# A recommendation tower on one core: an early order for tiles 1 to 3, three scanned tables instead of four, and products that nothing reads in TensorE's waits

**Profiler page.** One profiled execution on the slowest core, in us unless ns is written; L12 is line 12 of the kernel. 1 busy time (PEld: TensorE's weight loads), 2 busy tenths in 40 slices (PEclk: granted clock), 3 DMA queues, 4 the chain that ended last, 5 costly groups with the idle time before them and its releaser, 6 DMA issues.

```text
span 186.1 us, 2502 instructions
## 1 busy us (share of the span) xinstructions
PE 140.8 (76%) x906; PEld 105.7 (57%) x906; DVE 123.1 (66%) x220; ACT 57.4 (31%) x120; POOL 110.7 (60%) x110
## 2 busy tenths in 40 slices
PE   0843125996006991999749999998999899999795
PEld 0411013763004670868446787686777768779684
DVE  3799985568819799658974665699969656324000
ACT  3899402023000310042203322412431242242342
POOL 2778777878777787777877787788778300000000
PEclk9999999999755897599987999999999999999999
DMA  6999999999999999999994931780420100000000
GB/s 186 347 376 386 370 381 364 321 305 371 379 377 376 356 337 374 377 310 321 384 346 111 366 87 29 260 261 14 88 62 14 21 7 0 0 0 0 4 0 0
DMA packets 19984, 40.32 MB, mean 217 GB/s; under 512 B 4804, under 2 KB 8036, under 8 KB 19972
## 3 DMA queue, kind: packets, MB, share of 16 engines
q1 hardware_dynamic: 16256, 36.56, 57.2%
q0 software_dynamic: 3392, 3.48, 7.0%
q10 hardware_dynamic: 324, 0.13, 0.3%
HBM read 39.97 MB, written 0.18 MB: 216 GB/s over the span
## 4 chain that ended last, share of the span: by engine, by line
PE 50%; POOL 19%; DVE 16%; issue 7%; DMA 4%; ACT 3%
POOL gathered L452 19%; PE ps_h1b L879 10%; DVE scan_parts L667 8%; PE ps_h L905 8%; PE ps_h1a L879 6%; PE ps_look L836 4%; PE ps_s L905 4%; DMA gathered<-in_tbl,index 3%; DVE onehot L590 3%; PE ps_look L821 3%; PE ps_h1a L1021 2%; PE ps_left L867 2%; PE ps_s L844 2%; PE ps_right L867 1%; DMA index<-in_ids_rows 1%
## 5 line engine op out<-in xcount | busy, mean ns | idle before, releaser
L452 POOL DMA_INDIRECT gathered<-in_tbl,index x106 | 110.5, 1043 | 35.2 <-issue 32.0
L667 DVE TENSOR_REDUCE scan_parts<-rows 128x11 f32<-128x704 f32 x36 | 30.0, 878 | 1.4 <-DMA rows<-in_scan_tables 1.1
L879 PE MATMUL ps_h1b<-z,W_sb 128*128 128x256 f32 x104 | 28.6, 423 | 0.0
L608 DVE SCALAR_TENSOR_TENSOR picked<-row_all,ids_sb,ps_look 128x512 bf16<-128x512 uint8 x24 | 17.3, 745 | 13.7 <-PE ps_look L821 13.6
L879 PE MATMUL ps_h1a<-z,W_sb 128*128 128x256 f32 x104 | 24.8, 391 | 1.6 <-issue 1.5
L879 PEld LDWEIGHTS ps_h1b<-z,W_sb 128*128 128x128 f32 x104 | 22.1, 217 | 3.4
L879 PEld LDWEIGHTS ps_h1a<-z,W_sb 128*128 128x128 f32 x104 | 20.1, 195 | 5.0 <-issue 2.3
L821 PE MATMUL ps_look<-onehot,sum_parts 128*32 128x256 bf16 x192 | 9.2, 298 | 10.2 <-DVE sum_parts L585 10.2
L729 DVE TENSOR_REDUCE sum_parts<-rows 128x8 f32<-128x512 f32 (+1 forms) x23 | 15.9, 742 | 1.4 <-DMA rows<-in_small_tables 1.4
L905 PE MATMUL ps_h<-h,W_sb 128*128 128x256 f32 x56 | 15.6, 428 | 0.0
L836 PE MATMUL ps_look<-scan_onehot,scan_parts 128*99 128x256 bf16 x57 | 8.2, 293 | 8.4 <-DVE scan_parts L585 7.3
(11 more groups left out here) (110 smaller groups left out, 177.4 us busy)
## 6 DMA issues: line engine op xcount, KB each, us to landing
rows<-in_scan_tables SPq DMA_DIRECT2D x36, 352.0 KB, 13.1
block_all<-blocks_dram SPq DMA_DIRECT2D x14, 768.0 KB, 12.1
rows<-in_small_tables SPq DMA_DIRECT2D x11, 320.0 KB, 5.9
rows<-in_small_tables SPq DMA_DIRECT2D x12, 256.0 KB, 6.5
gathered<-in_tbl,index POOLq DMA_INDIRECT x106, 2.4
row_all<-row_dram SPq DMA_DIRECT2D x28, 48.0 KB
W_sb<-in_W SPq DMA_DIRECT2D x4, 256.0 KB, 13.4
keys_all<-keys_dram SPq DMA_DIRECT2D x3, 192.0 KB, 7.5
```

The lines of the kernel that those rows point to most:

```text
L452: pool.indirect_dma_start(gathered[:, b, n, :], None, tables[GATHERED[f]], bass.IndirectOffsetOnAxis(index[:, t * TILE_CHUNKS + c, f:f + 1 ...
L608: dve.scalar_tensor_tensor(picked[:, b, 2 * i:2 * i + 2, :].rearrange("p q n -> p (q n)"), row_all[:, b, 2 * i:2 * i + 2, :].rearrange("p ...
L667: dve.tensor_reduce(scan_parts[:, s, first:first + PIECE_ROWS], scan_rows[s % 2][:, k * PIECE_ROWS * DIM:(k + 1) * PIECE_ROWS * DIM].rearr ...
L879: last = pe.matmul(ps_first(t, n), W1_sb[:, k, n * P:(n + 1) * P], z[:, t % 2, k, :], start=(k == 0), stop=(k == KT - 1))
```

**Old kernel.**

| what | value |
|---|---|
| time, median of 3 | 188.06 us |
| the profiled execution | 187.88 us, span 186.1 us |
| busy: PE, DVE, ACT, POOL | 140.8, 123.1, 57.4, 110.7 us |
| chain that ended last | PE 50%, POOL 19%, DVE 16%, issue 7%, DMA 4%, ACT 3% |
| gathers (L452) | 106, mean 1043 ns, 0.3 us between them |
| table sums (L667) | 36, mean 878 ns |

**Task.**

```python
e = jnp.stack([tbl_f[ids[:, f]] for f in range(32)], axis=1)   # written out in the reference
s = jnp.sum(e, axis=-1)
z = s[:, ROW] * s[:, COL]                                       # all pairs i < j
h = jnp.concatenate([z, dense_ctx], axis=1)
h = jnp.maximum(h @ W_top1 + b_top1, 0.0)
h = jnp.maximum(h @ W_top2 + b_top2, 0.0)
y = h @ W_top3
```

**Patch.** Three tables are scanned, from tiles 2, 3 and 4; the rest of the rows are gathered (114 gathers for 106). Steps 0 to 2 follow a new order, `early_step`, on TensorE, with matching orders on ScalarE and VectorE: the first half of tile t+1's first layer, and tile t's whole second and third layers, stand ahead of tile t+1's gathered sums. The third layer of tiles 0 to 2 is two products on TensorE instead of a weighted sum on VectorE and one product. PSUM places of tile 0's first layer now hold for tiles 0 to 3. The load of the second scanned table is issued after that of tile 3's blocks. `keep_busy` writes products that nothing reads into PSUM places that are overwritten later.

```diff
-SCANNED = GATHERED[:-5:-1]
-FIRST_TILE = [2, 2, 3, 6]
+SCANNED = GATHERED[:-4:-1]
+FIRST_TILE = [2, 3, 4]
+EARLY = 3
-PLAN = {0: (8, 2, 4), 1: (4, 2, 4), 2: (3, 0, 0), 3: (0, 0, 4), 4: (2, 0, 3)}
+PLAN = [(0, 7, 2, 0), (3, 2, 2, 2), (4, 3, 2, 0)]
...
-            if t == 0:
+            if t <= EARLY:
                 return (ps_h1[0][:, 0:TB], ps_h1[1][:, 0:TB], ps_h2[:, 0:TB], ps_s[:, TB:2 * TB])[n]
...
             load_scanned(0)
-            load_scanned(1)
...
             load_blocks(3)
+            load_scanned(1)
...
+            for t in range(EARLY):
+                onehot_at, gather_at, split_at, end_at = PLAN[t]
                 build_onehot(t + 2)
                 if SCANS[t + 1]:
                     build_scan_onehot(t + 1)
+                sum_pieces(onehot_at)
+                pick_scan_rows(t + 1)
+                pick_rows(t + 2, 0)
+                pick_rows(t + 2, 1)
+                multiply_pairs(t + 1, 0)
+                pick_rows(t + 2, 2)
+                sum_pieces(gather_at)
+                sum_gathered(t + 1, 0)
+                split_gathered(t + 1)
+                sum_pieces(split_at)
+                multiply_pairs(t + 1, 1)
+                sum_pieces(end_at)
...
+            def third_layer_units(t):
...
+                for k in range(NT2):
+                    pe.wait_ge(h2_ready, t * NT2 + k + 1)
+                    last = pe.matmul(ps_y, W3_sb[:, k:k + 1], h2[:, k, :], start=(k == 0), stop=(k == NT2 - 1))
+                last.then_inc(y_in_psum, 1)
...
+            def early_step(t):
+
+                pe.wait_ge(h1_ready, (t + 1) * KT)
+                look_up_scanned(t + 1)
+                sums_of_small(t + 1)
+                pe.wait_ge(onehot_built, t + 2)
+                look_up(t + 2, 0)
+                look_up(t + 2, 1)
+                pair_factors(t + 1, 0)
...
+                second_layer_part(t, 0)
+                look_up(t + 2, 2)
+                second_layer_part(t, 1)
+                wait_first_half(t + 1)
+                first_layer_part(t + 1, 0, (0, 1))
+                first_layer_part(t + 1, 1, (0, 1))
+                third_layer_units(t)
+
+                pe.wait_ge(y_copied, t + 1)
+                first_layer_part(t + 1, 2, (0, 1))
+                keep_busy(ps_s[:, 0:TB], sel_pair[:, 0, 0, :], sums_t[:, :], 30 if t == 0 else 10)
+                sums_of_others(t + 1)
+                pair_factors(t + 1, 1)
+                first_layer_part(t + 1, 3, (0, 1))
+                pe.wait_ge(z_ready, t * 3 + 6)
+                first_layer_part(t + 1, 0, (2, 3))
+                first_layer_part(t + 1, 1, (2, 3)).then_inc(h1_in_psum, 1)
+                first_layer_part(t + 1, 2, (2, 3))
+                first_layer_part(t + 1, 3, (2, 3)).then_inc(h1_in_psum, 1)
...
+            def keep_busy(ps, weights, moving, count):
+
+                for _ in range(count):
+                    pe.matmul(ps, weights, moving, start=True, stop=True)
+
+            def keep_first(count):
+                keep_busy(ps_h2[:, 0:TB], onehot[:, 0, 0, 0:P], onehot[:, 0, 1, :], count)
...
             look_up_first(1)
+            pe.wait_ge(rows_copied, LOOKS - 1)
+            keep_first(30)
             look_up_first(2)
+            keep_first(8)
...
             sums_of_small(0)
+            keep_first(4)
...
             pair_factors(0, 0)
+            keep_first(12)
...
-            pe.wait_ge(h1_ready, KT)
-            second_layer(0)
-            for t in range(1, TILES - 2):
+            for t in range(EARLY):
+                early_step(t)
+            second_layer(EARLY)
+            for t in range(EARLY + 1, TILES - 2):
                 first_layer(t)
                 second_layer(t)
```

More of the change, by code:

```diff
@@ L102 @@
 LOOK_ORDER = [(t, False, i) for t in range(2) for i in range(LOOKS)]
[L103 to L107, removed]
+for step in range(TILES - 1):
+    LOOK_ORDER += [(step + 1, True, j) for j in range(scan_banks(step + 1))]
+    LOOK_ORDER += [(step + 2, False, i) for i in range(LOOKS if step + 2 < TILES else 0)]
 LOOK_NUMBER = {look: n for n, look in enumerate(LOOK_ORDER)}
@@ L513, in _ @@
             act.wait_ge(bias_in, 32)
-            for t in range(TILES - 2):
+            for t in range(EARLY):
                 first_units(t, 0)
-                if t >= 1:
+                first_units(t, 1)
+                copy_sums(2 * t + 3, small_sums)
+                copy_right(t + 1, 0)
+                second_units(t, 0)
+                second_units(t, 1)
+                copy_results(t, t + 1)
+                copy_sums(2 * t + 4, other_sums)
+                copy_right(t + 1, 1)
+            for t in range(EARLY, TILES - 2):
+                first_units(t, 0)
+                if t > EARLY:
                     copy_results(t - 1, t)
@@ L560, in _ @@
             copy_right_chunk(1)
-            act.wait_ge(h2_total_ready, t)
+            act.wait_ge(h2_total_ready, t - EARLY)
             second_units_chunk(0, 0)
@@ L678, in _, with sum_pieces @@
             summed = [0]
-            def sum_pieces(t, place):
-                for _ in range(PLAN[t][place] if t in PLAN else 0):
+            def sum_pieces(count):
+                for _ in range(count):
                     s, k = divmod(summed[0], PIECES)
@@ L707, in weigh_units @@
                                   ).then_inc(h2_scaled_ready, 1)
-                dve.wait_ge(h2_scaled_ready, t + 1)
+                dve.wait_ge(h2_scaled_ready, t + 1 - EARLY)
                 dve.scalar_tensor_tensor(h2_total[:, :], h2[:, 1, :], W3_sb[:, 1:2], h2_scaled[:, :],
@@ L760, in _ @@
             pick_rows(1, 2)
-            for t in range(TILES - 2):
+            for t in range(EARLY):
+                onehot_at, gather_at, split_at, end_at = PLAN[t]
                 build_onehot(t + 2)
-                if t >= 1:
-                    weigh_units(t - 1)
                 if SCANS[t + 1]:
                     build_scan_onehot(t + 1)
-                sum_pieces(t, 0)
+                sum_pieces(onehot_at)
[10 more added lines that the diff above has]
+                sum_pieces(end_at)
+            for t in range(EARLY, TILES - 2):
+                build_onehot(t + 2)
+                if t > EARLY:
+                    weigh_units(t - 1)
+                build_scan_onehot(t + 1)
                 pick_scan_rows(t + 1)
@@ L771, in _ @@
                 split_gathered(t + 1)
-                sum_pieces(t, 1)
                 pick_rows(t + 2, 0)
@@ L777, in _ @@
                 multiply_pairs(t + 1, 1)
-                sum_pieces(t, 2)
             t, b = LAST, 1
@@ L869, in pair_factors @@
                 last.then_inc(pairs_in_psum, 1)
+            def third_layer_units(t):
+                if t >= 1:
+                    pe.wait_ge(y_copied, t)
+                for k in range(NT2):
+                    pe.wait_ge(h2_ready, t * NT2 + k + 1)
+                    last = pe.matmul(ps_y, W3_sb[:, k:k + 1], h2[:, k, :], start=(k == 0), stop=(k == NT2 - 1))
+                last.then_inc(y_in_psum, 1)
             def third_layer(t, ps=ps_y):
-                pe.wait_ge(h2_total_ready, t + 1)
+                pe.wait_ge(h2_total_ready, t + 1 - EARLY)
                 if t >= 1:
@@ L890, in first_layer @@
                     if n == KT - 1:
-                        if t >= 1:
-                            third_layer(t - 1)
+                        third_layer(t - 1)
                         look_up_scanned(t + 1)
@@ L907, in second_layer_part @@
                 last.then_inc(h2_in_psum, 1)
+            def early_step(t):
[6 more added lines that the diff above has]
+                pair_factors(t + 1, 0)
+                if t == 0:
+                    pe.wait_ge(weights_in, 32)
+                second_layer_part(t, 0)
[16 more added lines that the diff above has]
+                first_layer_part(t + 1, 3, (2, 3)).then_inc(h1_in_psum, 1)
             def second_layer(t):
+                if t == EARLY:
+                    pe.wait_ge(h1_ready, (t + 1) * KT)
+                    look_up_scanned(t + 1)
                 sums_of_small(t + 1)
@@ L915, in second_layer @@
                 sums_of_others(t + 1)
-                if t == 0:
-                    pe.wait_ge(weights_in, 32)
                 second_layer_part(t, 0)
```

**After the run.** The kernel now needs 4.1% less time.

The kernel after takes 180.56 us (median of 4 runs, 179.94 to 180.95), the kernel before on the same chips 188.26 us: ratio 0.959, 95% interval 0.9546 to 0.9635. The profiled execution, the fastest of the four, took 179.94 us with a span of 178.1 us, 8.0 us less than the 186.1 us of before.

A forecast was written before the change was run, and what follows sets the result against it. Gathers on GpSimd were to set the pace until tile 6, with the rest of the chain unchanged but for 0.4 us: 188.1 - 6.7 + 1 is about 182; predicted 182.0 us, range 179.3 to 185.0, faster by over 1% at 0.87.

The forecast's parts named there:

- one table less ahead of tile 2 takes the table waits away: Early tiles: tile 2 waits for one table instead of two, tile 3 for two, tile 4 for three, at 114 gathers for 106.
- gathers would set the pace: GpSimd, by count of issues: tile 4 enters at about 111 instead of 117.2, tile 6 at about 143.5 instead of 149.9.
- The landing of a gather: After each tile's last gather: 0.94 us itself, 2.4 to 5.5 us to land, about 1.5 us for sum and split.
- One microsecond lost to a fallen clock ahead of tile 4: TensorE's wait before tile 4's sums has no products that nothing reads; a fallen clock may give back about 1 us.
- The sum as written: Whole kernel: 188.1 us, less 6.7 (6.3 plus 0.4 for the fourth table's products), plus 1 for the clock: about 182.
- the rest of the chain is shorter by 0.4 us for the fourth table's products: Last tile: the rest of the chain stays, shorter by some 0.4 us for the fourth table's products.
- the products that nothing reads cost little and shorten what follows: TensorE's gather waits, where the clock granted was 0.50: the products sit in waits, cost little and shorten what follows; no size.
- The way to fail that the forecast named: Early steps: VectorE's 19 us each plus late table loads hold back some 12 us, time 188; within 1% 0.09, slower 0.04.

**Why the prediction was right, and which of its terms were not.**

**The outcome.** Forecast were 182.0 us, in a range of 179.3 to 185.0, and faster; measured were 180.56 us for 188.26. The main cause is that TensorE no longer stands behind VectorE's sums of scanned tables (4.0 and 3.4 us before); the second is that the early order puts work into the wait for gathers that remains ahead of tile 2 (5.06 us in the old order, 2.27 in the new, both without the products that nothing reads). With the three tables alone in the old order the kernel took 183.7 us for 187.75 on the same chip, 4.05 us less. The early order on top, without any product that nothing reads, took 181.2 us, 2.5 us less again. The products on top of both bring about 1.0 us by the ratios (0.9643 to 0.959), inside overlapping intervals. What in the early order does it, the order itself, the third layer as products or the new order of loads, no run separates.

**That one table less ahead of tile 2 takes the table waits away: right.** TensorE's two waits for table sums (4.0 and 3.4 us before tiles 2 and 3) are gone; what is left of them at tile 3 are 1.32 and 1.80 us behind a one-hot and picks on VectorE, which sums four pieces (3.25 us) ahead of a pick.

**That gathers would set the pace: half right.** The forecast put tile 4's sums at about 111 and tile 6's at about 143.5, by counting gathers; they entered at 110.90 and 142.67. At tile 6 gathers did end last (a wait of 0.73 us), but at tiles 3, 4 and 5 TensorE had no wait for them, so the hit at tile 4 is luck: with the landing as measured, below, its gathers would have let it in at about 109.6 (an estimate: the last one's start at 105.77, 2.41 to land, 1.44 for sum and split), and TensorE came 1.3 us later. With ten gathers left out of tiles 2 to 6 the kernel took 178.68 us, about 1.9 us less by the ratios, though tile 6's last gather started 13.8 us earlier (125.05 for 138.82). A tile's twelve gathers took 16.4 and 16.7 us at tiles 5 and 6, TensorE's own work 15.4: TensorE, 1.3 us behind the gathers at tile 4, had caught up with them at tile 6, so the two end nearly together. The chain gives GpSimd 59% of the span only because the gathers run back to back from the start; it is no measure of what faster gathers would bring.

**The landing of a gather: mis-sized.** 0.94 us for the gather itself, then 2.4 us or more to land were added. The chain's 2.41 us, from 138.82 to VectorE's sum at 141.25, are counted from the start of the gather and hold the 0.94. One of the two was counted twice, so tile 6 came 0.8 us sooner than forecast: 138.82 + 2.41 + 1.44 for sum and split is 142.67.

**One microsecond lost to a fallen clock ahead of tile 4: wrong.** It rested on about 6 us of slack there. From 97.65 to 110.90 TensorE's longest wait was 0.93 us, and the granted clock was 1.00 in every window; even without the products that nothing reads, when TensorE did wait 1.03 us for tile 4's gathers, the clock was 1.00 from 90 to 120 us. The slack was used up at tile 3. Gathers alone would have let its sums in at 93.5 to 96.6 us (an estimate: the last one's start at 89.64, 2.41 to 5.48 us to land, 1.44 for sum and split); they entered at 100.04, since an early step takes TensorE 19.4 us even without a wait for gathers (tile 1 to tile 2, 57.79 to 77.20, in the kernel with ten gathers left out) and VectorE added some 2.2. The sum as written, 188.1 - 6.7 + 1, is 182.4, not 182.0; without the two terms, 0.8 and 1.0 us, it comes to 180.6, close to the 180.56 measured.

**That the rest of the chain is shorter by 0.4 us for the fourth table's products: right.** From the entry of tile 6's sums to the end it took 35.8 us before and 35.4 after. That is not all that the fourth table cost. With the three tables alone tiles 5 and 6 took 15.43 us each for 16.18 and 16.61 before, 1.9 us less, since VectorE had summed pieces ahead of the third layer there (four in 3.17 us at 121.93). The forecast took tile 6's place from the gathers and so did not need this term.

**That the products that nothing reads cost little and shorten what follows: right about the cost, and the gain depends on the rest.** In the kernel before they bring 3.0 us alone (184.76 for 187.75); with the three tables in the old order no clear gain (ratio 0.9747 for 0.9775); in the early order about 1.0 us. Without them the clock fell to 0.70 between 80 and 90 us and three groups of four products took 1.79 to 1.98 us for 1.03; tile 3's sums came only 0.4 us later, because VectorE was last there anyway. The Trainium skill, page "TensorE: Matmul & The Clock Gate", Part 1, states that the clock gate passes either half of TensorE's clock pulses or all of them (1.2 or 2.4 GHz), with no value between. The groups of four agree: from the start of one to the start of the next it was 0.87 us, or 1.70, 1.78 and 1.62, close to twice that; a window's 0.70 is a mixture in time.

**The way to fail that the forecast named, and how near it was.** It feared that VectorE, at about 19 us of work in each early step, and late table loads would hold the early steps back by some 12 us. VectorE was busy 14.5 to 15.9 us a step, so its load was put too high. But a delay of that size came when the early order kept the four tables and their load order: tile 4's sums entered 11.3 us later (122.16 for 110.90), and the kernel took 192.05 us for 188.76. The load that came late was not a table but tile 3's blocks, issued 7.2 us later than in the kernel after, behind two tables, and landed at 67.9 us. VectorE waited 6.00 us for them, TensorE 10.28 us for VectorE. By the ratios, and with the products that nothing reads in all four kernels, the early order saves 3.0 us with three tables (0.9747 to 0.959) and costs 5.9 with four (0.9843 to 1.0158). So it needs its loads sooner than the old one; whether the fourth table or the order of the loads was decisive was not tried.

**What to carry to other kernels.**

Before a reorder, list what every engine and the load queue must deliver at each early step: an order that fills one engine's wait pays only if its inputs come sooner as well. Here it saved 3.0 us with three tables and one load moved, and cost 5.9 with four tables and the old order of loads. A long share in the chain tells who was last, not by how much; add up the idle time at the meeting points for what a faster engine could bring. Here TensorE's waits for the gathers of tiles 2 and 6, 1.63 and 0.73 us, make 2.4, and leaving gathers out brought 1.7 to 1.9. Products that hold the clock are worth what the next wait does not swallow: here 3.0 us in the kernel before, nothing clear with three tables in the same order, where TensorE waited for gathers at tile 2.

**What the runs showed of the hardware.**

A gather that reads as 0.94 us with 0.30 us to the next did not always take that: seven of the 114 in the kernel after took 1.9 to 2.5 us, 4 to 18 gathers apart. Four of them, from GpSimd's timeline:

```profile
59.85 1.94 POOL L452 DMA_INDIRECT gathered<-in_tbl,index  x1 [0.30 <-issue]
...
83.36 2.23 POOL L452 DMA_INDIRECT gathered<-in_tbl,index  x1 [0.30 <-issue]
...
103.37 2.09 POOL L452 DMA_INDIRECT gathered<-in_tbl,index  x1 [0.30 <-issue]
...
115.75 2.14 POOL L452 DMA_INDIRECT gathered<-in_tbl,index  x1 [0.30 <-issue]
```

A forecast that counts gathers at 1.25 us each comes out 1.0 to 1.5 us too early for each of these; reading the time of the n-th gather off the trace, as was done in the forecast, holds them in: they came at other gathers in the two kernels, and the 78th, 90th and 102nd still started within 0.12 us of each other. And without the products that nothing reads, the price of the lower clock did not fall on the wait itself: the slow groups stood between 80.95 and 86 us, behind a wait of 2.27 us that ended at 79.25, and TensorE was busy 8.95 of the 10 us from 80 to 90 in which 0.70 was granted.
